# Attention score tiles as one stream of triples instead of pairs within each group

### Which function is being tuned?

```python
qkv = x @ w_qkv
q, k, v = jnp.split(qkv, 3, axis=-1)
q, k, v = (heads(q), heads(k), heads(v))          # 16 heads, 2048 rows, 8 channels
scale = 1.0 / jnp.sqrt(jnp.asarray(HEAD_DIM, dtype=x.dtype))
att = jnp.einsum('bhqd,bhkd->bhqk', q, k) * scale
att = jax.nn.softmax(att, axis=-1)
y = jnp.einsum('bhqk,bhkd->bhqd', att, v)
...
x = x + _L1_attn_ref(xn, ...) + _L1_ffn_ref(xn, ...)
```

### Which lines change?

The score tiles of all groups become one stream, cut into triples of three tiles that run over the ends of key tiles and groups. An exponential reads three banks; two triples lie in PSUM (banks 0 to 2 and 3 to 5), five in the probabilities (15 tiles instead of 16). TensorE steps by triples: a step computes a triple's scores, then the products of all units whose last tile lies in a triple at least two back. A step in which no unit is due runs the extras of the next unit ahead; the lists of units in which extras come now depend on the group's number modulo 3. ScalarE's gate (a tanh of the channel mixing in groups 4 to 7) comes after the group's last whole triple instead of two pairs before its end.

```diff
-    PAIRS = 2 * NKT - NV // 2
+    TILES = HG * NKT - NV
+    W = 3
+    PR = 5
-    V_UNITS = (1, 3, 4, 6, 8, 9)
+    V_UNITS = ((1, 3, 4, 7, 8, 9), (1, 3, 4, 6, 7, 9), (1, 3, 4, 6, 8, 9))
-    V_VALUES = 7
-    MIX_UNIT, MIX_FIRST = 10, 13
+    V_VALUES = (6, 8, 7)
+    MIX_UNITS = ((11, 12), (11, 13), (10, 13))
+    MIX_FIRST = (14, 15)
+    MIX_TILES = (10, 11, 12, 13)
...
             def exps(n):
                 act.wait_ge(S["scores_mm"], n + 1)
-                if n >= 8:
-                    act.wait_ge(S["pv_mm"], products_at(n - 8) + 1)
-                b = 2 * (n % 3)
-                act.activation(pair_probs[:, 2 * (n % 8):2 * (n % 8) + 2, :], psum[:, b:b + 2, :], ACT.Exp,
+                if n >= PR:
+                    act.wait_ge(S["pv_mm"], products_at(W * (n - PR) + W - 1) + 1)
+                b, s, w = W * (n % 2), W * (n % PR), min(W, ALL - W * n)
+                act.activation(pair_probs[:, s:s + w, :], psum[:, b:b + w, :], ACT.Exp,
                                scale=math.log(2.0) / UNIT).then_inc(S["exps_done"], 1)
...
-                    if k // G == 1 and n == pairs_before(k + 1) - 1 - 2:
-                        gate(k % G)
+                if k // G == 1:
+                    gate(k % G)
...
             def attend(k, kt):
-                n = pairs_before(k) + 2 * kt
+                first = tiles_before(k) + HG * kt
...
-                pe.wait_ge(S["exps_done"], n + 2)
+                pe.wait_ge(S["exps_done"], (first + HG - 1) // W + 1)
...
             def scores(n):
...
-                if n >= 3:
-                    pe.wait_ge(S["exps_done"], n - 2)
-                for h in range(2 * half, 2 * half + 2):
-                    mm = score(k, kt, h, 2 * (n % 3) + h % 2)
+                if n >= 2:
+                    pe.wait_ge(S["exps_done"], n - 1)
+                for m in range(W * n, min(W * (n + 1), ALL)):
+                    k, kt, h = tile_at(m)
+                    if k == 0 and kt % TPC == 0 and h == 0:
+                        pe.wait_ge(k_first_in[kt // TPC], 16 * (NB - 1))
+                    mm = score(k, kt, h, W * (n % 2) + m % W)
                 mm.then_inc(S["scores_mm"], 1)
...
-            def group(k):
-
-                units = NKT - 2 if k else NKT
-                for kt in range(units):
-                    for n in range(pairs_before(k) + 2 * kt + 2, pairs_before(k) + 2 * kt + 4):
-                        if n < pairs_before(GROUPS):
-                            scores(n)
-                    extras(k, kt)
-                    attend(k, kt)
-                if k:
-                    if k + 1 < GROUPS:
-                        scores(pairs_before(k + 1) + 1)
-                    attend_mixed(k)
+            def step(n, unit):
+
+                if n < TRIPLES:
+                    scores(n)
+                k, u, ahead = unit
+                while k < GROUPS and unit_end(k, u) < W * (n - 1):
+                    if not ahead:
+                        extras(k, u)
+                    if k and u == NKT - 2:
+                        attend_mixed(k)
+                    else:
+                        attend(k, u)
+                    k, u, ahead = (k, u + 1, False) if u + 1 < units_in(k) else (k + 1, 0, False)
+                if (k, u) == unit[:2] and not ahead and k < GROUPS and n >= 2:
+                    extras(k, u)
+                    ahead = True
+                return k, u, ahead
```

More of the change, by code:

```diff
@@ L229, in two_layer_kernel, with tiles_before, tile_at, products_at @@
         done_out = sem("done_out")
[L231 to L244, removed]
+        def tiles_before(k):
+            return 0 if k == 0 else HG * NKT + (k - 1) * TILES
+        ALL = tiles_before(GROUPS)
+        TRIPLES = (ALL + W - 1) // W
+        BRANCH = tiles_before((NQ - 1) * G) // W
+        assert BRANCH * W == tiles_before((NQ - 1) * G)
+        def tile_at(m):
+            if m < HG * NKT:
+                return 0, m // HG, m % HG
+            k, i = divmod(m - HG * NKT, TILES)
+            kt, h = divmod(i, HG)
+            return (k + 1, kt, h) if kt < KM else (k + 1, kt, h + 2)
+        def products_at(m):
+            k, kt, h = tile_at(m)
+            return k * NKT + kt + (1 if k and kt >= V_VALUES[k % 3] else 0)
+        def units_in(k):
+            return NKT if k == 0 else NKT - 1
+        def unit_end(k, u):
+            return min(tiles_before(k) + HG * u + HG - 1, tiles_before(k + 1) - 1)
         block = ctx.enter_context(nc.Block())
@@ L597, in exps @@
                 act.wait_ge(S["scores_mm"], n + 1)
-                if n >= 8:
-                    act.wait_ge(S["pv_mm"], products_at(n - 8) + 1)
-                b = 2 * (n % 3)
-                act.activation(pair_probs[:, 2 * (n % 8):2 * (n % 8) + 2, :], psum[:, b:b + 2, :], ACT.Exp,
+                if n >= PR:
+                    act.wait_ge(S["pv_mm"], products_at(W * (n - PR) + W - 1) + 1)
+                b, s, w = W * (n % 2), W * (n % PR), min(W, ALL - W * n)
+                act.activation(pair_probs[:, s:s + w, :], psum[:, b:b + w, :], ACT.Exp,
                                scale=math.log(2.0) / UNIT).then_inc(S["exps_done"], 1)
-            for n in range(4):
+            for n in range(3):
                 exps(n)
@@ L608, in _ @@
             for k in range((NQ - 1) * G):
-                for n in range(pairs_before(k) if k else 4, pairs_before(k + 1)):
+                for n in range(tiles_before(k) // W if k else 3, tiles_before(k + 1) // W):
                     exps(n)
-                    if k // G == 1 and n == pairs_before(k + 1) - 1 - 2:
-                        gate(k % G)
+                if k // G == 1:
+                    gate(k % G)
             with act.If(narrow):
-                for n in range(pairs_before((NQ - 1) * G), pairs_before(GROUPS)):
+                for n in range(BRANCH, TRIPLES):
                     exps(n)
@@ L1198, in wide_attention @@
             def wide_attention():
-                pe.wait_ge(S["exps_done"], pairs_before((NQ - 1) * G))
+                pe.wait_ge(S["exps_done"], BRANCH)
                 pe.wait_ge(S["acc_free"], (NQ - 1) * G + 2)
@@ L1281, in attend @@
                 for h in range(HG):
-                    mm = value(k, kt, h, pair_probs[:, (2 * n + h) % 16, :])
+                    mm = value(k, kt, h, pair_probs[:, (first + h) % (W * PR), :])
                 mm.then_inc(S["pv_mm"], 1)
@@ L1293, in attend_mixed @@
             def attend_mixed(k):
-                n = pairs_before(k) + PAIRS - 1
-                pe.wait_ge(S["exps_done"], n + 1)
+                last = tiles_before(k + 1) - 1
+                pe.wait_ge(S["exps_done"], last // W + 1)
                 for t in range(HG, NV):
@@ L1300, in attend_mixed @@
                 for h in range(2, HG):
-                    mm = value(k, KM, h, pair_probs[:, (2 * n + h - 2) % 16, :])
+                    mm = value(k, KM, h, pair_probs[:, (last - HG + 1 + h) % (W * PR), :])
                 mm.then_inc(S["pv_mm"], 1)
@@ L1325, in scores @@
             def scores(n):
-                k, kt, half = pair_at(n)
-                if k == 0 and kt % TPC == 0 and half == 0:
-                    pe.wait_ge(k_first_in[kt // TPC], 16 * (NB - 1))
                 if n == 0:
                     pe.wait_ge(S["shifted"], 1)
-                if n == 2:
+                if n == 1:
                     pe.wait_ge(S["v_aug_ready"], 1)
-                if n >= 3:
-                    pe.wait_ge(S["exps_done"], n - 2)
-                for h in range(2 * half, 2 * half + 2):
-                    mm = score(k, kt, h, 2 * (n % 3) + h % 2)
+                if n >= 2:
+                    pe.wait_ge(S["exps_done"], n - 1)
+                for m in range(W * n, min(W * (n + 1), ALL)):
+                    k, kt, h = tile_at(m)
+                    if k == 0 and kt % TPC == 0 and h == 0:
+                        pe.wait_ge(k_first_in[kt // TPC], 16 * (NB - 1))
+                    mm = score(k, kt, h, W * (n % 2) + m % W)
                 mm.then_inc(S["scores_mm"], 1)
@@ L1363, in channel_mix @@
                     pe.wait_ge(S["v_read"], NV * (k + 1))
[L1364 to L1367, removed]
+                if r == 0:
+                    mix_half(b, 4, g, i, S["fk_mm"])
+                if r == 1:
+                    mix_half(b, 3, g, i, S["fr_mm"])
                 if r == 2 and i == 0:
@@ L1385, in extras @@
                     value_tiles(2 + (u - 1) // 2, (0, 1) if u % 2 else (2, 3))
-                v_units = V_UNITS if k else V_FIRST
+                v_units = V_UNITS[k % 3] if k else V_FIRST
+                mix_units = MIX_TILES if k // G == 3 else MIX_UNITS[k % 3] if k else MIX_FIRST
                 if k + 1 < GROUPS:
@@ L1389, in extras @@
                         v_scores(k + 1, v_units.index(u))
[L1390 to L1393, removed]
+                    if u in mix_units:
+                        channel_mix(k, mix_units.index(u))
+                if k and u == V_VALUES[k % 3]:
```

(27 more changed lines are left out.)

### Where does the old version spend its time?

One profiled execution on the slowest core, in us unless ns is written; L12 is line 12 of the kernel. 1 busy time (PEld: TensorE's weight loads), 2 busy tenths in 40 slices (PEclk: granted clock), 3 DMA queues, 4 the chain that ended last, 5 costly groups with the idle time before them and its releaser, 6 DMA issues.

```text
span 589.6 us, 10885 instructions
## 1 busy us (share of the span) xinstructions
PE 512.0 (87%) x3869; PEld 165.3 (28%) x3870; DVE 469.6 (80%) x588; ACT 502.9 (85%) x659; POOL 65.2 (11%) x87
## 2 busy tenths in 40 slices
PE   6995999786998989989898989888898989898976
PEld 5544999641211111111111111111111112121212
DVE  6699997653599797989788797979798988979722
ACT  2273676155999999999999999999999999999994
POOL 6472554310000000000000000000000000000000
PEclk9896999877999999999999999999999999999999
DMA  8623664204400000000000000000000000001000
GB/s 202 197 84 57 172 185 137 73 20 103 93 0 6 2 5 6 1 4 2 6 1 6 1 6 1 6 4 3 4 1 6 1 7 1 6 1 40 2 23 20
DMA packets 23521, 22.04 MB, mean 37 GB/s; under 512 B 6396, under 2 KB 17182, under 8 KB 23472
## 3 DMA queue, kind: packets, MB, share of 16 engines
q1 hardware_dynamic: 22224, 19.27, 12.8%
q0 software_dynamic: 1248, 2.14, 1.1%
HBM read 12.52 MB, written 5.19 MB: 30 GB/s over the span
## 4 chain that ended last, share of the span: by engine, by line
ACT 42%; PE 32%; issue 14%; DVE 5%; DMA 3%; POOL 2%; ACTq 0%; SPq 0%; POOLq 0%; DVEq 0%
ACT probs L601 41%; PE psum L1267 13%; PE psum L1307 4%; PE psum L1096 3%; PE psum L1105 3%; POOL routed L459 2%; PE psum L1354 1%; DMA buf_b<-routed 1%; DVE stats L632 1%; DVE xn L643 1%; PE psum L1161 1%; PE psum L1342 1%; PE psum L1370 1%; PE psum L1356 1%; PE psum L1090 1%
## 5 line engine op out<-in xcount | busy, mean ns | idle before, releaser
L601 ACT ACTIVATE probs<-psum 128x1024 f32<-128x1024 f32 x467 | 433.6, 1083 | 9.3 <-PE psum L1307 6.8
L1267 PE MATMUL psum<-probs,v_aug 128*9 128x512 f32 x1868 | 254.2, 600 | 48.2 <-ACT probs L601 47.3
L914 DVE SCALAR_TENSOR_TENSOR region_q<-region_q 128x1536 f32<-128x1536 f32 x90 | 157.1, 1746 | 1.1
L1307 PE MATMUL psum<-region_k 32*128 32x512 f16 x1024 | 117.2, 386 | 1.7 <-ACT probs L601 0.9
L1307 PEld LDWEIGHTS psum<-region_k 32*128 32x128 f16 x1024 | 27.1, 91 | 211.3 <-ACT probs L601 189.9
L1267 PEld LDWEIGHTS psum<-probs,v_aug 128*9 128x9 f32 x1868 | 30.2, 89 | 141.9 <-ACT probs L601 134.1
L902 DVE TENSOR_SCALAR region_q<-psum 128x512 int32<-128x512 f32 x90 | 61.6, 684 | 6.9 <-PE psum L1307 6.9
L920 DVE SCALAR_TENSOR_TENSOR wkv_in<-region_q 128x1536 f32<-128x1536 f32 x30 | 52.5, 1748 | 0.0
L874 DVE STREAM_TRANSPOSE y_work<-psum 128x512 f32<-128x512 f32 x15 | 10.7, 716 | 39.0 <-PE psum L1267 39.0
L518 ACT ACTIVATE v_aug<-psum,b 128x128 f32<-128x128 f32 x92 | 26.3, 368 | 14.3 <-PE psum L1096 14.3
L1267 PE MATMUL psum<-wkv_in,v_aug 128*9 128x512 f32 x180 | 31.2, 595 | 0.0
(11 more groups left out here) (175 smaller groups left out, 397.2 us busy)
## 6 DMA issues: line engine op xcount, KB each, us to landing
region_q<-in_expert_w SPq DMA_DIRECT2D x23, 256.0 KB, 2.7
region_k<-wkv_in SPq DMA_DIRECT2D x18, 128.0 KB, 2.7
region_q<-in_expert_w SPq DMA_DIRECT2D x1, 2048.0 KB, 16.6
routed<-pad SPq DMA_DIRECT2D x1, 1518.0 KB, 12.5
buf_b<-routed SPq DMA_DIRECT2D x23, 64.0 KB
xs<-in_x SPq DMA_DIRECT2D x4, 256.0 KB, 3.7
buf_b<-moe SPq DMA_DIRECT2D x4, 256.0 KB, 3.5
xn<-y_work SPq DMA_DIRECT2D x60, 16.0 KB
```

What stands on the lines that cost most here:

```text
L601: act.activation(pair_probs[:, 2 * (n % 8):2 * (n % 8) + 2, :], psum[:, b:b + 2, :], ACT.Exp, scale=math.log(2.0) / UNIT).then_inc(S["exps ...
L914: step(dve.scalar_tensor_tensor(v_sum, v_sum if i else v_mant, EXP_POLY[i], v_mant, ALU.add, ALU.mult))
L1267: return pe.matmul(bank[6 + k % 2][32 * h:32 * h + HD + 1, :], v_aug[:, kt, HG * (k % G) + h, :], p, start=(kt == 0), stop=(kt == (KM if k ...
L1307: return pe.matmul(bank[b], k_stack[rows, g, P * kt:P * (kt + 1)], q_stack[rows, g, r * CH:(r + 1) * CH], start=True, stop=True)
```

### What were the times without the change?

| what | value |
|---|---|
| time, median of 3 | 587.68 us (586.14 to 589.53) |
| time of the profiled execution | 591.37 us |
| its span | 589.6 us |
| PE busy | 512.0 us, 87% of the span |
| ACT busy | 502.9 us, 85% |
| DVE busy | 469.6 us, 80% |
| chain that ended last, by engine | ACT 42%, PE 32%, issue 14%, DVE 5% |

### What did the forecast say?

ScalarE's exponentials were taken to set the attention's pace: 9 us less, with 4 us of stalls for TensorE's load and 2 us for the gates given back, net 3 to 4 us less: 584 us, range 576 to 593.

### Did it help?

New time over old: 1.0070, so slower.

The changed kernel takes 592.51 us, the median of 6 runs (589.74 to 594.15), against 587.87 us before (6 runs, 586.14 to 589.53): a ratio of 1.0070, with a 95% interval of 1.0047 to 1.0094. It is slower by 0.7%, though its exponentials became cheaper.

A forecast was written before the change was run, and what follows sets the result against it.

The forecast's parts named there:

- the way to a slower kernel that the prediction described: Attention's exponentials: a third bank costs 485 ns, exponentials take 440 us, kernel about 600 us; chance of slower by over 0.5%: 0.28.
- The price of a triple: ScalarE's exponentials in the attention: a third bank adds about 435 ns, 1363 ns per triple, 424 us in all.
- The rival: ScalarE's exponentials: third bank 485 ns, 1413 ns per triple, 440 us, kernel about 600 us; chance of slower by over 0.5%: 0.28.
- TensorE's load: TensorE in the attention: four triples take 4.35 us where twelve tiles took 4.14, some 95 to 97% of the faster pace.
- the 4 us allowed: Stalls allowed in the attention for TensorE at 95 to 97% with only two triples in PSUM as slack: 4 us.
- The gates: ScalarE's tanh after the group's last triple, nearer to the product it waits for: 2 us of stalls.
- VectorE, at 83%, has room for that: VectorE in the attention, busy 41.30 of 50 us, was taken to have room for the 3 to 4 us gain.
- exponentials 9 us less: ScalarE's exponentials in the attention: 311 triples and one single tile come to 424 us, 9 us less than before.

### Why was the prediction wrong?

**The main cause.** The prediction said 584 us, faster; the measured time was 592.5, slower than the 587.9 before. It lies inside the upper end of the predicted range (576 to 593) by luck: the way to a slower kernel that the prediction described did not occur. The change made the exponentials cheaper, and two places in its new order gave more than that back. The larger is the list of units in which TensorE computes V scores: in the groups with k % 3 = 1 the fifth stood in unit 7, where VectorE had not yet read the fourth from the same bank. TensorE stood still for 6.8 us in five such waits (0.93 to 1.60 us each), the next triple's scores were held up behind, and ScalarE ran dry. With that one entry put back to unit 8, as in the list before, the kernel took 584.4 us, and groups 1 to 14 went from 385.0 to 377.9 us. The smaller is the gates' tanh at the end of its group, which waited 5.3 us on ScalarE; with it alone moved two triples later the kernel took 587.6 us. With both moved it took 580.5 us, 1.1% faster than before.

**The price of a triple: right.** The prediction took 1363 ns per triple from the growth of activations between 512 and 2048 columns, and 424 us for all exponentials. A stretch of the timeline without waits in the kernel after shows

```profile
448.76 23.14 ACT L615 ACTIVATE probs<-psum 128x1536 f32<-128x1536 f32 x17
```

The last of the 17 lasts about 1.505 us, so the spacing is (23.14 - 1.505) / 16 = 1.352 us; all of them filled 423.0 us. The rival, a third bank at 485 ns and 1413 ns per triple, did not occur. By the Trainium skill, "ScalarE: Activation LUTs", section "What ACT_TABLE_LOAD costs", an activation with immediate scale and bias takes 186 ns + 0.833 ns per column, and neighbours overlap by about 93 ns; an estimate from that page is 1.37 us per triple. The trace agrees within 2% on the sum; its parts differ: one of 1536 columns lasts 1.505 us where the page's figures give 1.466, and neighbours overlap by 0.153 us.

**TensorE's load: sized right, and not what made the kernel slower.** The prediction put TensorE at 95 to 97% of the faster pace and allowed 4 us of stalls for that. In the kernel with both moves TensorE is busy 355.4 of 373.0 us of the attention, 95%, and that kernel is the fastest of all. There ScalarE's idle time in groups 1 to 14 is 6.3 us, against 2.7 before: 3.6 us more, near the 4 us allowed. A run meant to lighten TensorE, the changed kernel with three of the four products of VectorE's probabilities and the values of the last key tile left out in 15 groups, took 592.3 us, but it proves nothing of the load: all such products together kept TensorE busy for 32.0 us, as with none left out. The Trainium skill, "Perfetto Trace Analysis", section "Identifying the Most-Contended Engine", warns that a busy share of matmuls is no good measure of how near TensorE is to its limit. The trace agrees: 180 matmuls and 90 of them show the same 32.0 us.

**The gates: the right place, too small a size.** The prediction named the wait for the product and gave it 2 us. It was 5.3 us of idle time in three of four gates. Moving the tanh two triples later was worth 3.4 to 4.9 us alone by the timed runs; in the traces of groups 1 to 14 it was 2.4 us alone and 4.1 us once the V score stood in unit 8 (377.9 to 373.8 us). In two of the groups, 4 and 7, the second half of the product stands in unit 13, in a step that also computes products of values, and the tanh waited 2.19 us each time.

**The step that failed: "VectorE, at 83%, has room for that".** With these words the prediction put waits for VectorE at nothing; they cost 7.1 us in groups 1 to 14. VectorE's busy time in them did not change (328.2 us before, 328.3 after), but a share of busy time says nothing of when VectorE gets to a given instruction. It reads V banks in a fixed sequence, and after the third it first does two conversions of 0.96 us and a polynomial term of 1.76 us. The timeline of the kernel before shows the place as it was:

```profile
509.85 0.68 DVE L902 TENSOR_SCALAR region_q<-psum 128x512 int32<-128x512 f32 x1
510.57 0.96 DVE L908 TENSOR_SCALAR region_q<-region_q 128x1536 int32<-128x1536 int32 x1
511.56 0.96 DVE L910 TENSOR_SCALAR region_q<-region_q 128x1536 int32<-128x1536 int32 x1
512.56 1.76 DVE L914 SCALAR_TENSOR_TENSOR region_q<-region_q 128x1536 f32<-128x1536 f32 x1
514.23 0.68 DVE L902 TENSOR_SCALAR region_q<-psum 128x512 int32<-128x512 f32 x1
```

From the third read to the fourth it takes 514.23 - 509.85 = 4.38 us, and in the changed kernel the same (508.83 to 513.21 us), at ScalarE's other pace. The list before left units 4 to 8 between the third and the fifth V score; the changed one left units 4 to 7 in those groups, at a faster pace. TensorE's timeline of the kernel before, at the scores of units 7 and 8 (the fifth matmul of unit 8 is the fifth V score):

```profile
514.12 0.40 PE L1307 MATMUL psum<-region_k 32*128 32x512 f16 x4
...
516.28 0.60 PE L1307 MATMUL psum<-region_k 32*128 32x512 f16 x5
```

The fourth read ends at 514.23 + 0.68 = 514.91 us: in time for unit 8, too late for unit 7. So this could have been read before the result: the diff shows the list, the trace the times. The prediction instead treated stalls as a lump of 4 us for TensorE's load.

TensorE did not step around the late V score. By the Trainium skill, "PSUM — Partial Sum Buffer", section "Engine vs sequencer instructions", matmuls start and complete in program order. The trace of the changed kernel agrees: the waiting matmul starts at 513.95 us, the values at 514.27, the next triple's scores at 515.25, and ScalarE has then idled for 1.05 us.

**The sum.** In groups 1 to 14 the kernel before took 380.8 us, the changed one 385.0, with the V score put right 377.9, with the gates moved as well 373.8. So the two places cost 7.1 + 4.1 = 11.2 us, and without them the triples gain 7.0 us: ScalarE is busy 10.6 us less (378.1 to 367.5 us) and idle 3.6 us more. Beside the prediction's terms for the whole kernel: exponentials 9 us less, stalls 4 us, gates 2 us, VectorE nothing. The first two held, the gates cost twice as much, and the missing term was the largest loss. That the rest of the new order (the extras in steps without products, five triples of probabilities) costs or brings something of its own was not tried apart.

### What carries over to other kernels?

When a faster engine shortens a schedule that is written down in units, every hand-off to an engine whose sequence has not changed comes earlier by its clock: list these hand-offs and compare each with that engine's own durations. An in-order engine that waits a microsecond for a side job holds up the main stream behind it; with two buffers of 1.35 us there is little to absorb that: moving one matmul by one unit, in five of the 16 groups, gave 6.5 to 8.1 us. And when work is taken away to test whether a busy engine is to blame, look first whether its time fell: here three of four products were left out, their time stayed at 32.0 us, and the unchanged total proved nothing.

### What did the runs show of the hardware?

Three score tiles at once cost TensorE about as much as four. The timeline of a stretch of the kernel after:

```profile
404.99 0.39 PE L1321 MATMUL psum<-region_k 32*128 32x512 f16 x3
...
405.31 1.04 PE L1281 MATMUL psum<-probs,v_aug 128*9 128x512 f32 x8
...
406.29 0.40 PE L1321 MATMUL psum<-region_k 32*128 32x512 f16 x4
...
406.62 1.05 PE L1281 MATMUL psum<-probs,v_aug 128*9 128x512 f32 x8
```

A triple's three scores hold TensorE for 405.31 - 404.99 = 0.32 us until the values begin, a triple's and a V score together for 406.62 - 406.29 = 0.33 us. In the next step four such matmuls took 408.13 - 407.60 = 0.53 us. By the program the first four are of the four different heads (0, 1, 2 and the V score's 3), each on its own 32 rows; in the second the triple has heads 3, 0 and 1 and the V score is of head 0 again. A second score on rows already in use cost 0.2 us more.

Values behave alike: one head's product alone took 0.96 us, four heads' together 0.98 us (the V products at 404 us, in the run that left three out and in the changed kernel).

A stop of TensorE can be followed by its lower clock. In the three traces that have the five long waits (the changed kernel, the one with the gates moved, the one with V products left out) the granted clock was 0.66 to 0.75 in the five microseconds around or behind one or two of the waits of about 1.6 us, and a group of eight matmuls with values took up to 1.90 us instead of 1.04. In groups 1 to 14 of the kernel before and of the two with the V score in unit 8 it stayed at 1.00. So the 7.1 us hold some of that too; the share was not taken apart.

TensorE's clock at the start of the attention differed from one profiled execution to the next, with the engine busy for all 5 us from 145 to 150 us in each. The changed kernel and the one with the gates moved have the same program up to the gates, and yet the first group ended at 171.0 us in the one (clock 1.00 in that stretch) and at 175.6 us in the other (0.54): as much as the effect that was looked for.
